# Scattering and gathering expert rows by rank in a fused cross-attention and mixture-of-experts kernel

**Profile.** The page is one execution under the profiler, slowest core; times in us unless marked ns, Lnnn a source line. Parts: engine busy times, 40 slices in busy tenths (PEclk is TensorE's granted clock), DMA queues, the critical chain, the costliest instruction groups (busy, mean ns, idle before and its releaser), DMA issues.

```text
span 459.8 us, 10427 instructions
## 1 busy us (share of the span) xinstructions
PE 404.6 (88%) x3180; PEld 328.8 (72%) x3180; DVE 357.8 (78%) x812; ACT 288.1 (63%) x459; POOL 282.8 (62%) x225
## 2 busy tenths in 40 slices
PE   2999878988999899878979989999999999989952
PEld 1655345666666566557868779999999999968841
DVE  7789967999999999988696987677555778736664
ACT  1767168988988988993372466666666666653210
POOL 8303529999999999940677777740006666037772
PEclk9999857999999999976887999999999999999986
DMA  8886444545435444251635377986567888463342
GB/s 274 307 278 244 143 169 144 152 127 177 148 119 166 147 135 143 93 182 41 228 143 164 139 230 230 295 272 193 180 202 235 267 290 274 150 200 98 102 139 91
DMA packets 74759, 84.04 MB, mean 183 GB/s; under 512 B 7136, under 2 KB 64352, under 8 KB 74720
## 3 DMA queue, kind: packets, MB, share of 16 engines
q1 hardware_dynamic: 67280, 63.87, 43.0%
q0 software_dynamic: 6624, 19.15, 13.0%
q10 hardware_dynamic: 816, 0.52, 0.4%
HBM read 39.99 MB, written 41.68 MB: 178 GB/s over the span
## 4 chain that ended last, share of the span: by engine, by line
PE 42%; DVE 23%; issue 11%; POOL 9%; DMA 8%; SPq 3%; ACT 3%; DVEq 1%; POOLq 0%; ACTq 0%
PE psU L1590 10%; POOL gat L775 9%; DVE mx L828 7%; PE psYB L1612 5%; DMA gat<-sorted_y,idx 4%; PE psS L1274 3%; PE psX L1568 3%; PE psST L1355 3%; DVE osum L934 3%; PE psH L1496 2%; PE psG L1496 2%; PE psY L1476 2%; DVE xres L1219 2%; PE psGT L1602 2%; PE psK L1286 2%
## 5 line engine op out<-in xcount | busy, mean ns | idle before, releaser
L753 POOL TENSOR_TENSOR plo<-p,phi 128x1024 f16<-128x1024 f32 x61 | 129.8, 2148 | 18.9 <-ACT p L559 18.0
L775 POOL DMA_INDIRECT gat<-sorted_y,idx x64 | 63.7, 996 | 82.0 <-DMA sorted_y<-yb 58.6
L764 POOL DMA_INDIRECT sorted_x<-xn,idx x64 | 65.9, 1029 | 39.4 <-DVE idx L1091 20.2
L828 DVE TENSOR_REDUCE mx<-psS 128x4 f32<-128x512 f32 x128 | 83.4, 683 | 7.1 <-PE psS L1274 7.0
L557 ACT ACTIVATE phi<-psST 128x1024 f16<-128x1024 f32 x64 | 65.8, 1027 | 18.5 <-PE psST L1355 17.8
L1590 PE MATMUL psU<-Wex,xbhi 128*128 x376 | 69.8, 283 | 1.7 <-DVE xblo L1195 1.7
L559 ACT ACTIVATE p<-psST 128x1024 f32<-128x1024 f32 x64 | 65.8, 1029 | 0.0
L1274 PE MATMUL psS<-ks,qs 96*128 96x512 f32 x128 | 56.2, 485 | 9.1 <-DVE mx L828 6.2
L1590 PEld LDWEIGHTS psU<-Wex,xbhi 128*128 128x128 f32 x376 | 58.2, 191 | 1.9 <-issue 1.9
L1590 PE MATMUL psU<-Wex,xblo 128*128 x188 | 53.1, 282 | 0.0
L1355 PE MATMUL psST<-qs,ks 128*128 128x512 f32 x128 | 46.1, 445 | 3.0 <-DMA qs<-mrow 2.2
(11 more groups left out here) (191 smaller groups left out, 934.3 us busy)
## 6 DMA issues: line engine op xcount, KB each, us to landing
sorted_x<-zero SPq DMA_DIRECT2D x32, 384.0 KB, 3.2
xn<-sorted_x SPq DMA_DIRECT2D x46, 256.0 KB, 3.8
sorted_y<-yb SPq DMA_DIRECT2D x46, 256.0 KB, 3.2
q_scratch<-qhl SPq DMA_DIRECT2D x24, 256.0 KB, 2.5
qs<-q_scratch SPq DMA_DIRECT2D x32, 192.0 KB, 3.0
W_raw<-in_W SPq DMA_DIRECT2D x14, 384.0 KB, 4.4
W_raw<-in_W POOLq DMA_DIRECT2D x6, 384.0 KB, 4.9
cT<-in_ctxT SPq DMA_DIRECT2D x4, 512.0 KB, 10.7
```

The lines of the kernel that those rows point to most:

```text
L753: pool.tensor_tensor(plo[r][:], p32[r][:], phi[r][:], ALU.subtract).then_inc(plo_made, 1)
L764: pool.indirect_dma_start(xs_dram[half], bass.IndirectOffsetOnAxis(ap=idx[:, b, k:k + 1], axis=0), xn2[:, b, :], None).then_inc(scattered[ ...
L775: pool.indirect_dma_start(gat[b % GATS][:, k * D:(k + 1) * D], None, ys_dram[half], bass.IndirectOffsetOnAxis(ap=idx[:, b, k:k + 1], axis=0))\
L828: dve.tensor_reduce(mx[slot][:, :, g // GH, g % GH], psS[g % 2][:].rearrange("p (q t) -> p q t", q=QUADS), AX, ALU.max).then_inc(max_made, 1)
```

**Old kernel.**

| what | value |
|---|---|
| profiled execution: its own time, its span | 461.53 us, 459.8 us |
| TensorE busy, VectorE busy, ScalarE busy, GpSimd busy | 88%, 78%, 63%, 62% |
| mean granted TensorE clock | 0.935 |
| scatter issues (L764) | 64, mean 1.029 us |
| gather issues (L775) | 64, mean 0.996 us |
| first loads of sorted pairs issued (L450) | 264.95 us |
| transposes of pair 0 on TensorE (L1568) | 268.38 us |
| up product (L1590) of pair 1, of pair 2 starts | 275.15 us, 277.24 us |
| last product into `psYB` (L1612) starts, the piece's length | 404.28 us, 1.60 us |
| VectorE `glo` (L1017) of the last shared step starts | 446.97 us |
| gather to landing, median | 3.7 us |

**Reference program.**

```python
x = x + xattn(layernorm(x), ctx_2048, ...)                 # 16 batches of 128 rows, D = 256
x = x + ffn(layernorm(x), ...)

def ffn(x, w_router, we1, we3, we2, ws1, ws3, ws2):        # T = 2048 tokens, E = 16, H = 128, HS = 512
    xt = x.reshape(T, D)
    probs = softmax(xt @ w_router)
    top_w, top_i = top_k(probs, 4)
    top_w = top_w / sum(top_w, axis=-1, keepdims=True)
    cw = zeros((T, E)).at[arange(T)[:, None], top_i].add(top_w)
    g = silu(einsum('td,edh->teh', xt, we1)) * einsum('td,edh->teh', xt, we3)
    g = g * cw[:, :, None]
    moe_out = einsum('teh,ehd->td', g, we2)
    shared = silu(xt @ ws1) * (xt @ ws3) @ ws2
    return shared / 5 + moe_out * (4 / 5)
```

**Change tried.** The scatter runs rank by rank, the lowest sorted rows (`k = 3`, then `k = 2`) of all eight blocks first. Pair 0 holds the first two sorted blocks, which only ranks 3 and 2 can reach, and it now waits for those 16 DMAs; pair 1 waits for the other 16. Since `xn2` is still being read then, pair 0 is loaded into the first gather buffer. On TensorE the up product of pair 0 moves ahead of the down product of shared step 7 and of the transposes of pair 1; ScalarE copies `ghi` of step 7 after the exponential of the router and after `xbhi` of pair 0, and VectorE makes `xblo` of pair 0 ahead of the last weight split (`low_w(13)`), of `glo` of step 7 and of `xblo` of pair 1, and adds the shared output of chunk 1 after them.

At the end, the second half's gathers run rank by rank too, lowest first: those of rank `k` wait for the sorted blocks up to number `46 - k` only, which is 22 of the 24 pairs for `k = 3`, 23 for `k = 2` and `k = 1`, and all for `k = 0`. The two gather buffers serve as eight slots of one row each. VectorE adds four gathered rows after each shared step from step 8 on; the shared output is added ahead of rank 0, for the last chunk just before the last four rows, and each block is stored after its rank 0 row. A few semaphores are also merged (identity matrix, `minus_hi`, `table`).

```diff
@@ -211,6 +211,11 @@
 
         xb = [xn2[:, 2 * i:2 * i + 2, :] for i in range(XB)]
 
+        xb_first = gat[0][:, 0:2 * D].rearrange("p (s d) -> p s d", s=2)
+
+        def rows_at(i):
+            return xb_first if i == 0 else xb[i % XB]
+
         def raw_of(u):
             return W_raw[:, u, 1, :]
 
...
@@ -285,8 +290,9 @@
         gT_psum, gb_hi_made, gb_lo_made = sem("gT_psum"), sem("gb_hi_made"), sem("gb_lo_made")
         yb_psum, yb_made = sem("yb_psum"), sem("yb_made")
         yb_out = [sem(f"yb_out{i}") for i in range(YB)]
-        gathered = [sem(f"gathered{i}") for i in range(GATS)]
-        rows_added, stored, table_zero = sem("rows_added"), sem("stored"), sem("table_zero")
+        gathered = [sem(f"gathered{i}") for i in range(GATS * TOP)]
+        lowest_scattered = sem("lowest_scattered")
+        rows_added, stored = sem("rows_added"), sem("stored")
 
         class Steps:
 
...
@@ -346,6 +352,14 @@
 
         def first_block(i):
             return i % HP * 2
+
+        def row_number(b, k):
+
+            return (TOP - 1 - k) * HT + b - HT
+
+        def gat_row(q):
+            i = q % (GATS * TOP)
+            return gat[i // TOP][:, i % TOP * D:(i % TOP + 1) * D]
 
         STEPS_BEFORE = TOKEN_HALVES * SHARED
         STEPS = NC * SHARED
...
@@ -447,7 +461,7 @@
             def load_block(i):
                 n, j = blocks_of(i), first_block(i)
                 wait(sp, xb_psum, i - XB + 1)
-                sp.dma_start(xb[i % XB][:, 0:n, :], xs_t[i // HP][:, j:j + n, :]).then_inc(xb_in[i % XB], 16)
+                sp.dma_start(rows_at(i)[:, 0:n, :], xs_t[i // HP][:, j:j + n, :]).then_inc(xb_in[i % XB], 16)
 
             def store_block(i):
                 n, j = blocks_of(i), first_block(i)
...
@@ -470,8 +484,12 @@
             for u in LATE[11:]:
                 load_late(u)
             for i in range(ALL_PAIRS + LAG):
-                if i % HP == 0 and i < ALL_PAIRS:
-                    sp.wait_ge(scattered[i // HP], 16 * HT * TOP)
+                if i == 0:
+                    sp.wait_ge(lowest_scattered, 16 * HT * 2)
+                elif i == 1:
+                    sp.wait_ge(scattered[0], 16 * HT * (TOP - 2))
+                elif i == HP:
+                    sp.wait_ge(scattered[1], 16 * HT * TOP)
                 if i < ALL_PAIRS:
                     load_block(i)
                 if i >= LAG:
...
@@ -480,7 +498,7 @@
                 if b < HT:
                     sp.wait_ge(rows_added, b + 1)
                 else:
-                    sp.wait_ge(shared_added, b // 2 + 1)
+                    sp.wait_ge(rows_added, HT + row_number(b, 0) + 1)
                 sp.dma_start(out_t[:, b, :], xres[:, b, :]).then_inc(stored, 16)
             sp.wait_ge(stored, 16 * NB)
 
...
@@ -625,7 +643,6 @@
             high_g(6)
             silu(7)
             high_late(12, 13)
-            high_g(STEPS_BEFORE - 1)
             act.wait_ge(shifted, 1)
             act.activation(pr[:], lg[:], ACT.Exp).then_inc(exps, 1)
             act.activation(warm[:], warm[:], ACT.Silu)
...
@@ -660,6 +677,7 @@
                    .then_inc(yb_made, 1)
 
             high_xb(0)
+            high_g(STEPS_BEFORE - 1)
             high_xb(1)
             for i in range(ALL_PAIRS + 2):
                 if i < ALL_PAIRS:
...
@@ -759,22 +777,40 @@
                 pool.wait_ge(idx_made, half + 1)
                 pool.wait_ge(xn_made, NB + CT * (half + 1))
                 pool.wait_ge(xa_made, CT * (half + 1))
-                for b in range(HT * half, HT * (half + 1)):
-                    for k in range(TOP):
+
+
+                for k in reversed(range(TOP)):
+                    for b in range(HT * half, HT * (half + 1)):
+                        done = lowest_scattered if half == 0 and k >= TOP - 2 else scattered[half]
                         pool.indirect_dma_start(xs_dram[half], bass.IndirectOffsetOnAxis(ap=idx[:, b, k:k + 1], axis=0),
-                                                xn2[:, b, :], None).then_inc(scattered[half], 16)
-            for half in range(TOKEN_HALVES):
-                pool.wait_ge(scattered[half], 16 * HT * TOP)
-            for half in range(TOKEN_HALVES):
+                                                xn2[:, b, :], None).then_inc(done, 16)
+            pool.wait_ge(lowest_scattered, 16 * HT * 2)
+            pool.wait_ge(scattered[0], 16 * HT * (TOP - 2))
+            pool.wait_ge(scattered[1], 16 * HT * TOP)
+
+            def stored_to(block):
+
+                pairs = HP + block // 2 + 1
                 for i in range(YB):
-                    pairs = HP * (half + 1)
                     pool.wait_ge(yb_out[i], 16 * ((pairs - i + YB - 1) // YB))
-                for b in range(HT * half, HT * (half + 1)):
-                    wait(pool, rows_added, b - GATS + 1)
-                    for k in range(TOP):
-                        pool.indirect_dma_start(gat[b % GATS][:, k * D:(k + 1) * D], None, ys_dram[half],
-                                                bass.IndirectOffsetOnAxis(ap=idx[:, b, k:k + 1], axis=0))\
-                            .then_inc(gathered[b % GATS], 16)
+
+            stored_to(-1)
+            for b in range(HT):
+                wait(pool, rows_added, b - GATS + 1)
+                for k in range(TOP):
+                    pool.indirect_dma_start(gat[b % GATS][:, k * D:(k + 1) * D], None, ys_dram[0],
+                                            bass.IndirectOffsetOnAxis(ap=idx[:, b, k:k + 1], axis=0))\
+                        .then_inc(gathered[b % GATS * TOP + k], 16)
+            pool.wait_ge(rows_added, HT)
+
+            for k in reversed(range(TOP)):
+                stored_to(HBLK - 1 - k)
+                for b in range(HT, NB):
+                    q = row_number(b, k)
+                    wait(pool, rows_added, HT + q - GATS * TOP + 1)
+                    pool.indirect_dma_start(gat_row(q), None, ys_dram[1],
+                                            bass.IndirectOffsetOnAxis(ap=idx[:, b, k:k + 1], axis=0))\
+                        .then_inc(gathered[q % (GATS * TOP)], 16)
 
 
         @block.vector
...
@@ -1026,7 +1061,8 @@
             def add_shared(c):
                 dve.wait_ge(down_done, SHARED * (c + 1))
                 if c >= HT // CT:
-                    dve.wait_ge(rows_added, CT * (c + 1))
+
+                    dve.wait_ge(rows_added, HT + row_number(c * CT + CT - 1, 1) + 1)
                 for i in range(2):
                     here = xres[:, c * CT + 2 * i:c * CT + 2 * i + 2, :].rearrange("p b d -> p (b d)")
                     dve.tensor_tensor(here, psD[c % 2][i][:], here, ALU.add).then_inc(shared_added, 1)
...
@@ -1184,9 +1219,7 @@
             owners(0)
             product(7)
             low_w(11)
-            low_g(7)
             low_w(12)
-            low_w(13)
 
             def low_xb(i):
                 n = blocks_of(i)
...
@@ -1211,11 +1244,21 @@
                                   gbhi[i % GB][:, 0:n, :].rearrange("p s t -> p (s t)").bitcast(f32), ALU.subtract)\
                    .then_inc(gb_lo_made, 1)
 
+            def sum_rows(first_q, last_q):
+
+                for q in range(first_q, last_q + 1):
+                    b, k = HT + q % HT, TOP - 1 - q // HT
+                    dve.wait_ge(gathered[q % (GATS * TOP)], 16 * (HT // GATS + q // (GATS * TOP) + 1))
+                    wait(dve, rows_added, HT + q - HT + 1)
+                    if k == 0:
+                        dve.wait_ge(shared_added, 2 * (b // CT + 1))
+                    dve.scalar_tensor_tensor(xres[:, b, :], gat_row(q), cwk[:, b, k:k + 1], xres[:, b, :],
+                                             ALU.mult, ALU.add).then_inc(rows_added, 1)
+
             def combine_rows(b):
-                dve.wait_ge(gathered[b % GATS], 16 * TOP * (b // GATS + 1))
-                if b < HT:
-                    dve.wait_ge(shared_added, 2 * (b // CT + 1))
+                dve.wait_ge(shared_added, 2 * (b // CT + 1))
                 for k in range(TOP):
+                    dve.wait_ge(gathered[b % GATS * TOP + k], 16 * (b // GATS + 1))
                     ins = dve.scalar_tensor_tensor(xres[:, b, :], gat[b % GATS][:, k * D:(k + 1) * D], cwk[:, b, k:k + 1],
                                                    xres[:, b, :], ALU.mult, ALU.add)
                     if k < TOP - 1:
...
@@ -1223,8 +1266,10 @@
                 ins.then_inc(rows_added, 1)
 
             low_xb(0)
+            low_w(13)
+            low_g(STEPS_BEFORE - 1)
+            low_xb(1)
             add_shared(1)
-            low_xb(1)
             for i in range(ALL_PAIRS + 1):
                 if i < ALL_PAIRS:
                     product_b(i)
...
@@ -1251,12 +1296,12 @@
             for n in range(STEPS_BEFORE, STEPS):
                 product(n)
                 low_g(n)
-                if n > STEPS_BEFORE:
-                    combine_rows(HT + n - STEPS_BEFORE - 1)
-                if n == STEPS_BEFORE + SHARED + 1:
```

(38 more changed lines are left out.)

**Outcome.** Run time stayed within half a per cent, up by 0.45%.

| kernel | median | range | runs |
|---|---|---|---|
| before | 461.83 us | 459.86 to 464.81 | 20 |
| changed | 464.23 us | 461.56 to 466.99 | 20 |

The ratio is 1.0045, with a 95% interval of 1.0026 to 1.0064: the changed kernel is slower by about 2.4 us. Its profiled execution, of 466.99 us with a span of 465.2 us, is one of its longest, so stretches are compared here, not the two spans.

The account below looks back on a forecast made before the run. TensorE was taken to bound the kernel from about 277 to 406 us, the 32 gathers from 409 us. 462.2 + 3.8 (start) - 2.5 (end) gave about 463.5 us; predicted 463.3 us, range 458.8 to 466.8 us.

Parts of the forecast that it names:

- a loss at the start: Where the sorted pairs begin: pair 1's up product near 278.3 us instead of 275.15, pair 2's near 281; cost about 3.8 us.
- The shorter wait for the scatter is hardly on the path: Before pair 0: halving the scatter wait matters little, since TensorE reached pair 0's transposes with no wait on the load.
- The first up product starts a little later: Pair 0: moving ghi frees about 0.6 us, the 0.95 us weight split follows xblo; start about 273.4 us instead of 273.27.
- The down product no longer fills the idle time: Shared step 7's down product (1.4 us) comes after the up product, then pair 1's transposes and copies (0.6 and 0.7 us).
- The products behind the idle stretch take what they took before: Start of sorted pairs: step 7's down product priced at 1.4 us, with no lower clock mentioned.
- The end gives 2.5 us: After the last shared step: down product ends near 451 us, four sums near 454.3 instead of 456.8; gain about 2.5 us.
- The rival that finer waits hold GpSimd back: At the end: waits behind single sums delay gathers, end gives nothing and costs 1 us: 467 us; slower by over 1% 0.10.

**Why the prediction was right, and where a step was missing.**

The prediction was 463.3 us, within 1% of before, as a small sum of a loss at the start and a gain at the end. The changed kernel took 464.2 us against 461.8 us, ratio 1.0045 (1.0026 to 1.0064). **The main cause of the outcome is the new order of the three engines where the sorted pairs begin.** With that order put back and all else of the change kept, the kernel took 458.1 us; with that order alone on the kernel before it took 466.2 us. The rest of the change is a gain of 3.4 us, and the order turned it into a loss of 2.4 us.

- **The shorter wait for the scatter is hardly on the path: right.** Pair 0's load was issued at 252.27 us in the changed kernel and its transposes ran at 270.60 us, behind TensorE's dense work, as before. With the new order alone on the kernel before, and so with a single wait for the whole scatter, the profiled run did wait 1.09 us for that load; the split wait guards against about that much.
- **The first up product starts a little later, since the last weight split now lies between `xblo` and it: right in direction.** It started 4.99 us after the transposes of pair 0, 4.89 us before; 5.0 us was forecast. ScalarE's exponential between two table loads held `xbhi` in both, and `xblo` behind it; in the changed kernel the split came last, from 274.44 us. With the split put back ahead of `xblo`, the up product started 4.17 us after the transposes. The row of a table load has 1.28 us and the exponential followed at once. The Trainium skill, "ScalarE: Activation LUTs", section "What ACT_TABLE_LOAD costs", has about 1283 ns for the load, which this trace bears out, and about 1380 ns of drain besides, which it does not.
- **The down product no longer fills the idle time, and pair 1 comes later by it: right.** With TensorE kept busy by 34 transposes that nothing needs, the way from pair 0's transposes to pair 2's up product was 12.39 us against 8.86 us before: 3.5 us by order alone, where 3.8 us were forecast.
- **The products behind the idle stretch take what they took before: this is the step that was missing.** The sum priced the down product of step 7 at 1.4 us and left the up product of pair 0 as it was (1.53 us). They took 2.56 and 2.72 us. TensorE had sat idle for 4.39 us, and the granted clock was 0.50 from 275.5 to 281.0 us, which is 1.2 GHz instead of 2.4. With the idle stretch filled, the clock stayed at 1.00, the two took 1.62 and 1.44 us, and the kernel 461.7 us instead of 464.2. The start cost 5.97 us in the profile, 3.5 by the order and 2.4 by the clock; in the profile of another kernel with the same start it was 5.46 us. The forecast start of the up product implied that idle stretch almost to the tenth of a microsecond, but what the clock would do behind it was not asked. By the Trainium skill, "TensorE: Matmul & The Clock Gate", section "What's actually happening", an idle array falls to 1.2 GHz and only activity brings 2.4 GHz back; the trace agrees, with 5.5 us of work at the lower level behind 4.39 us of idleness. Before the change the array was never idle there for more than 1.71 us at a time, and the clock read 1.00 throughout.
- **The end gives 2.5 us: right up to VectorE's last sum, but not to the end of the program.** Gathers started 1.8 us earlier relative to the last products into `psYB` (1.6 was forecast), the last sums now waited for the last shared step's down product, and VectorE's last end came 3.32 us earlier. But then 1.39 us were given back: from VectorE's last end to the end of the span it is 4.42 us instead of 3.03. SyncE, which ends the program, saw the last store land and then waited another 2.2 us for TensorE's instruction queue, where it had been 0.2 us. That wait was no term of the sum. Net, the end gave 1.9 us in the profiles. With all gathers behind the last store again the kernel took 465.2 us, and of the 1.9 us 1.6 were gone.
- **Not forecast, and small: the middle became 0.9 us shorter.** From the up product of pair 2 to the last products into `psYB` it took 126.15 to 126.18 us in every profile of a kernel with the finer waits for gathers, 127.04 us before and 126.66 us in the one other run with the old waits. In the profile before, VectorE stood 1.24, 1.32 and 1.09 us in front of three blocks' landed rows during the pairs; in the profile after, it did not wait for a gather there at all. No run isolated it, so the cause is not shown.
- **The rival that finer waits hold GpSimd back: it did not come.** The gathers kept their spacing, 32 issues from 414.81 to 454.77 us, 1.29 us each, where it was 1.33 us.

The forecast was a loss of 3.8 us and a gain of 2.5 us, 1.3 us in all. The two profiles have a loss of 6.0 us at the start and gains of 0.9 us in the middle and 1.9 us at the end, 3.2 us in all without the part ahead of pair 0; the medians have 2.4 us. Of the 3.4 us that the rest of the change gains in the medians, the profile with the old order places 1.8 us at the end and 0.9 us in the middle; what is left lies ahead of pair 0, where nearly the same code varies by 3 us between runs, and stays open. That the time would change by little, as a loss at the start against a gain at the end, came from the mechanism. The change of the time was forecast as 1.1 us and measured as 2.4 us. That the forecast missed the time by only 0.9 us is in part luck: the clock (2.4 us) and what came behind VectorE's last sum (1.4 us) were left out, and the shorter middle (0.9 us) and VectorE's earlier end (0.8 us more than forecast) covered part of it.

**What to carry to other kernels.**

A piece of independent work that stands between two dependent steps is a filler of the wait between them. Moving the dependent step ahead of it does not start it sooner when another engine holds it; it only empties the wait, and moves the filler to where it costs its full time. When a forecast opens an idle stretch of TensorE of some microseconds, price the work behind it at the lower clock, from rows of the same kernel, and read the granted clock of the stretch before anything else. And when a change has two places, test them apart: here one part was worth 0.6% faster and the other 0.9% slower, and together they moved the time by less than 0.5%. And when work at the end is reordered, look beyond the last sum and the last store: the program ends with the queue that ends last.

**What the runs showed of the hardware.**

The clock's fall was not tied to the instant of the idleness: with the idle stretch 0.8 us shorter it stayed at 0.99 for the first 0.5 us of work and then read 0.50 for 3.1 us. The last down product came after an idle wait of 3.4 us in two kernels that differ only in what the gathers wait for, and took 2.63 us in the one and 1.70 us in the other. In a third, with a wait of 3.44 us, it took 2.94 us.

The end of the program was the other surprise. In all five profiles of kernels with the new end SyncE waited 1.9 to 3.2 us for TensorE's instruction queue at the end, in both with the old end 0.2 us. SyncE's waits, changed kernel:

```profile
SPq L84 <- PEq L84: 2.2, 1, 2.2
SPq L84 <- DMA out<-xres: 1.4, 1, 1.4
```

and the kernel before:

```profile
SPq L84 <- DMA out<-xres: 1.4, 1, 1.4
SPq L84 <- PEq L84: 0.2, 1, 0.2
```

TensorE's last product ended at 457.63 us in the changed kernel and at 450.64 us before, and the span closed 7.6 and 9.2 us behind it. Over all five profiles with the new end the span closed 7.3 to 8.6 us behind the end of TensorE's last product, but always 10.2 to 10.3 us behind the start of the last down product, whether this took 1.70, 2.46 or 2.94 us. With the old end it was 12.1 us twice, with the 0.2 us of waiting. So with the new end the program ended with TensorE's queue, and the length of the last down product made no difference to that in these five; what still counted was when it could start, and so the sums and gathers ahead of it. What TensorE's queue does in that time stays open. All five profiles with the new end have one instruction fetch more (17 on queue 14, where both with the old end have 16), and no run took it apart.
